# An attention and feed-forward kernel: the row maxima turned by VectorE and sent through DRAM, the next batch prepared in single score banks, and the rows of q and k laid out in another order

## The edit

Five things change. The maxima of a unit are turned by VectorE (a transpose in blocks of 32 x 32) instead of by TensorE; GpSimd splits them, and they are stored to DRAM and loaded from it into the rows of `qx`; TensorE and ScalarE have no part in it. The next batch is prepared in eight pieces of one score bank each, which ScalarE copies to SBUF and GpSimd splits, instead of four pieces of two maxima banks each, split by ScalarE and VectorE. The pieces of batch 1 start in the 13 steps ahead of the second pass. The columns of `wqk` are put in the order (element, j, group, side), so that stores of q and k cover all 128 partitions; q is stored in three copies per half (parts 0, 1, 0) instead of four, and `qx` and `kx` are filled by four transfers of 16 rows per unit instead of two of 32. All of k of batch 0 is stored before its first load, where group 0 went ahead. The butterflies are issued in groups of five operations between the splits; ScalarE copies the rows of ones in `kx` that VectorE used to write. The diff, cut to its core:

```diff
-PREP = {9: "xt", 11: "k", 13: "q", 15: "v"}
-
-
-def prepared(s):
-
-    if s // BATCH + 1 < B and s % BATCH in PREP:
-        return PREP[s % BATCH], s // BATCH + 1
+PIECES_OF_BATCH = (("xt", 0), ("xt", 1), ("k", 0), ("k", 1), ("v", 0), ("v", 1), ("q", 0), ("q", 1))
+PIECE_STEPS = (10, 12, 14, 17, 19, 21, 23, 26)
+FIRST_PIECE_STEPS = (3, 5, 7, 9, 11, LEAD + 1, LEAD + 3, LEAD + 5)
+NPIECES = len(PIECES_OF_BATCH)
+
+
+def piece_at(c):
+
+    if c < LEAD + 10:
+        return FIRST_PIECE_STEPS.index(c) if c in FIRST_PIECE_STEPS else None
+    b, local = (c - LEAD) // BATCH + 1, (c - LEAD) % BATCH
+    if 2 <= b < B and local in PIECE_STEPS:
+        return (b - 1) * NPIECES + PIECE_STEPS.index(local)
...
-    q_dram = nc.dram_tensor("q_parts", (B, 2, NG, 2, PARTS, PARTS, D, 2, QH), FP32, kind="Internal").ap()
+    q_dram = nc.dram_tensor("q_parts", (B, 2, NG, 2, PARTS + 1, D, 2, QH), FP32, kind="Internal").ap()
     k_dram = nc.dram_tensor("k_parts", (B, NG, 2, PARTS, D, 2, N), FP32, kind="Internal").ap()
+    m_dram = nc.dram_tensor("m_rows", (UNITS, PARTS, 32, 4, 32), FP32, kind="Internal").ap()
...
-            def store_k(b, g0, g1, done):
+            def store_k(b):
                 for i in range(PARTS):
-                    sp.wait_ge(part1_ready if i == 0 else part2_ready, parts_of(b, 0))
-                    sp.dma_start(k_dram[b, g0:g1, :, i].rearrange("g s e j t -> (g s) (e j) t"),
-                                 qkp[g0 * 32:g1 * 32, 1, i, :].bitcast(FP32)).then_inc(done, 16)
-
-            def store_q(b, half, g0, g1, done):
-                for i in range(PARTS):
-                    sp.wait_ge(part1_ready if i == 0 else part2_ready, parts_of(b, 1 + half))
-                    for rep in range(PARTS):
-                        sp.dma_start(q_dram[b, half, g0:g1, :, i, rep].rearrange("g s e j t -> (g s) (e j) t"),
-                                     qkp[g0 * 32:g1 * 32, 0, i, half * QH:(half + 1) * QH].bitcast(FP32)
-                                     ).then_inc(done, 16)
+                    if b == 0:
+                        sp.wait_ge(part1_ready if i == 0 else part2_ready, parts_of(0))
+                    elif i == 0:
+                        sp.wait_ge(piece_split, splits_before(piece_of("k", b, 1) + 1))
+                    sp.dma_start(k_dram[b, :, :, i].rearrange("g s e j t -> (e j) (g s) t"),
+                                 qkp[:, 1, i, :].bitcast(FP32)).then_inc(k_stored, 16)
+
+            def store_q(b, half):
+                for n in range(PARTS + 1):
+                    if b == 0:
+                        sp.wait_ge(part2_ready if n == 1 else part1_ready, parts_of(1 + half))
+                    elif n == 0:
+                        sp.wait_ge(piece_split, splits_before(piece_of("q", b, half) + 1))
+                    sp.dma_start(q_dram[b, half, :, :, n].rearrange("g s e j t -> (e j) (g s) t"),
+                                 qkp[:, 0, n % 2, half * QH:(half + 1) * QH].bitcast(FP32)
+                                 ).then_inc(q_stored[half], 16)
 
             def load_k(b, g):
                 for side in range(2):
-                    sp.dma_start(side_rows(kx, PROD, side)[:, g].rearrange("r j t -> r (j t)").bitcast(FP32),
-                                 k_dram[b, g:g + 1, side].rearrange("o i e j t -> o (i e) (j t)")
-                                 .to_broadcast([PARTS, PARTS * D, 2 * N])).then_inc(k_loaded[g], 16)
+                    for rep in range(PARTS):
+                        r0 = side * HALF + rep * PARTS * D
+                        sp.dma_start(kx[r0:r0 + PARTS * D, g].rearrange("r j t -> r (j t)").bitcast(FP32),
+                                     k_dram[b, g, side].rearrange("i e j t -> (i e) (j t)")).then_inc(k_loaded[g], 16)
 
             def load_q(b, half, g):
                 for side in range(2):
-                    sp.dma_start(side_rows(qx, PROD, side)[:, g].rearrange("r j t -> r (j t)").bitcast(FP32),
-                                 q_dram[b, half, g, side].rearrange("i r e j t -> (i r e) (j t)")
-                                 ).then_inc(q_loaded[g], 16)
+                    for rep in range(PARTS):
+                        r0 = side * HALF + rep * PARTS * D
+                        sp.dma_start(qx[r0:r0 + PARTS * D, g].rearrange("r j t -> r (j t)").bitcast(FP32),
+                                     q_dram[b, half, g, side, rep:rep + PARTS].rearrange("i e j t -> (i e) (j t)")
+                                     ).then_inc(q_loaded[g], 16)
...
-                sp.wait_ge(m_copied, u + 1)
+                sp.wait_ge(m_part2, u + 1)
+                for i in range(PARTS):
+                    sp.dma_start(m_dram[u, i].rearrange("c a r -> a c r"), mparts[:, u % 2, i, :].bitcast(FP32)
+                                 ).then_inc(m_stored, 16)
+                sp.wait_ge(m_stored, MLOAD * (u + 1))
                 for side in range(2):
-                    sp.dma_start(qx[side * HALF + SROWS:side * HALF + ROWS, u % NG]
-                                 .rearrange("i j t -> i (j t)").bitcast(FP32),
-                                 mrow[side * MCOLS // 2:(side + 1) * MCOLS // 2, :]).then_inc(m_loaded[u % 2], 16)
+                    sp.dma_start(m_rows(u, side), m_of_side(u, side)).then_inc(m_loaded[u % 2], 16)
...
-            store_k(0, 0, 1, first_k)
-            sp.wait_ge(first_k, KST)
+            store_k(0)
+            sp.wait_ge(k_stored, KST)
             load_k(0, 0)
-            store_k(0, 1, NG, k_stored)
-            store_q(0, 0, 1, NG, q_stored[0])
             load_unit(1)
             load_unit(2)
             load_unit(3)
-            store_q(0, 1, 0, NG, q_stored[1])
+            store_q(0, 1)
...
-                if u % (2 * NG) == 2 and b < B:
-                    store_k(b, 0, NG, k_stored)
-                    store_q(b, 0, 0, NG, q_stored[0])
-                    store_q(b, 1, 0, NG, q_stored[1])
+                if u % (2 * NG) == 4 and b < B:
+                    store_k(b)
+                    store_q(b, 0)
+                    store_q(b, 1)
...
+            def split_piece(n):
+                (kind, half), b = PIECES_OF_BATCH[n % NPIECES], n // NPIECES + 1
+                if kind == "xt":
+                    return
+                pool.wait_ge(piece_read, n + 1)
+                new = fresh[:, n % 2, :]
+                if kind == "v":
+                    nc.gpsimd.tensor_tensor(
+                        vst[:, b % 2, 4 * half:4 * half + 4, :, :, 0:D].rearrange("p t g h c -> p t (g h) c"),
+                        new.rearrange("p (t h c) -> p t h c", h=H, c=D),
+                        bv[:, :].rearrange("p (h c) -> p h c", c=D).unsqueeze(1).to_broadcast([P, 4, H, D]),
+                        ALU.add).then_inc(piece_split, 1)
+                    return
+                w = "qk".index(kind)
+                pool.wait_ge(k_stored, KST * b)
+                for h in range(2):
+                    pool.wait_ge(q_stored[h], QST * b)
+                cols = slice(half * QH, (half + 1) * QH)
+                nc.gpsimd.tensor_copy(qkp[:, w, 0, cols], new).then_inc(piece_part1, 1)
+                pool.wait_ge(piece_part1, 4 * (b - 1) + 2 * (kind == "q") + half + 1)
+                nc.gpsimd.tensor_tensor(qkp[:, w, 1, cols], new, qkp[:, w, 0, cols].bitcast(FP32), ALU.subtract
+                                        ).then_inc(piece_split, 1)
+
+            def split_m(u):
+                pool.wait_ge(mchain, CH * (u + 1))
+                if u > 1:
+                    pool.wait_ge(m_stored, MLOAD * (u - 1))
+                nc.gpsimd.tensor_copy(mparts[:, u % 2, 0, :], mt[:, :]).then_inc(m_part1, 1)
+                pool.wait_ge(m_part1, u + 1)
+                nc.gpsimd.tensor_tensor(mparts[:, u % 2, 1, :], mt[:, :], mparts[:, u % 2, 0, :].bitcast(FP32),
+                                        ALU.subtract).then_inc(m_part2, 1)
+
+            bf_done = 0
+            for c in range(TOTAL + 1):
+                if c % STEPS == 0 and c > 0:
+                    split_m(c // STEPS - 1)
+                if piece_at(c) is not None:
+                    split_piece(piece_at(c))
+                if c == LEAD + 2:
+                    pool.wait_ge(exp_scores, 1)
+                    load_stage(0)
+                    load_stage(1)
+                    pool.wait_ge(w_ffn_loaded, 16 * N_FFN_W)
+                    pool.wait_ge(setup_copied, 2)
+                if c > 2 * STEPS and 2 <= c % STEPS < 7 and bf_done < BF_STEPS - 2:
+                    butterfly_step(bf_done)
+                    bf_done += 1
+                for b in range(2, B):
+                    if c == (b - 1) * BATCH - 3 * STEPS + 7:
+                        batch_xn(b)
+            assert bf_done == BF_STEPS - 2
...
+            for n in range(PARTS + 1):
+                act.wait_ge(part2_ready if n == 1 else part1_ready, parts_of(1))
+                act.dma_start(q_dram[0, 0, :, :, n].rearrange("g s e j t -> (e j) (g s) t"),
```

(204 more changed lines are left out.)

113 lines of the change are left out of this document (41 added, 72 removed).

## What the kernel has to compute

```python
def block(x):                          # x: (4, 1024, 128) float32
    x = x + layernorm(attention(layernorm(x)))
    return x + layernorm(ffn(layernorm(x)))

def attention(x):                      # 16 heads, head size 8
    q, k, v = split(x @ W_qkv + b_qkv, 3, axis=2)
    energy = einsum('bqhe,bkhe->bqhk', q, k)          # 1024 x 1024 for each head
    attn = softmax(energy, axis=-1) / sqrt(128)
    return einsum('bihv,bvhd->bihd', attn, v).reshape(B, N, E) @ W_out + b_out

def ffn(x):                            # hidden size 512, two butterflies of 9 stages
    h = butterfly(x @ W_exp + b_exp, up_weights)
    h = butterfly(gelu(h + up_bias, approximate=False), down_weights)
    return h @ W_con + b_con + down_bias
```

## Where the time went without the edit

| | before |
|---|---|
| time, median of three runs | 937.1 us |
| the profiled execution: its time, its span | 939.06 us, 937.3 us |
| mean granted TensorE clock | 0.939 |
| PE busy | 790.5 us, 84% |
| DVE busy | 739.7 us, 79% |
| ACT busy | 644.6 us, 69% |
| POOL busy | 214.5 us, 23% |
| DMA, moved | 50.38 MB |
| first pass: `mx<-ps`, 512 reductions | 625.3 us, 1225 ns each |
| `pr<-ps`, 1024 exponentials | 556.0 us, 595 ns each |
| TensorE's wait for the first `kx<-k_parts` | 21.1 us, once |
| TensorE's wait for `qx<-mrow` | 10.4 us, once |
| TensorE's waits for ScalarE's exponentials | 67.7 us, 107 times |

### One profiled run, no edit

The page is one execution under the profiler, slowest core; times in us unless marked ns, Lnnn a source line. Parts: engine busy times, 40 slices in busy tenths (PEclk is TensorE's granted clock), DMA queues, the critical chain, the costliest instruction groups (busy, mean ns, idle before and its releaser), DMA issues.

```text
span 937.3 us, 17293 instructions
## 1 busy us (share of the span) xinstructions
PE 790.5 (84%) x6596; PEld 319.8 (34%) x6596; DVE 739.7 (79%) x994; ACT 644.6 (69%) x1216; POOL 214.5 (23%) x232
## 2 busy tenths in 40 slices
PE   4154987988999889999999889989989999899995
PEld 2021323333333333333333323333333333345874
DVE  5884867899888768888888678888888888736763
ACT  2001855777888757888887578788788888876774
POOL 5221999997000300000000000000000000012664
PEclk9555988999999989999999889999999999999998
DMA  4223112533111002211110013011100000001101
GB/s 137 105 87 120 61 46 83 174 127 104 42 39 39 16 16 83 84 33 41 41 41 16 13 29 135 13 46 44 43 30 16 16 17 16 20 26 34 49 22 46
DMA packets 26836, 50.38 MB, mean 54 GB/s; under 512 B 3331, under 2 KB 13828, under 8 KB 25734
## 3 DMA queue, kind: packets, MB, share of 16 engines
q1 hardware_dynamic: 22934, 38.66, 13.2%
q0 software_dynamic: 2592, 9.44, 3.0%
q10 hardware_dynamic: 1232, 1.20, 0.4%
HBM read 31.73 MB, written 17.04 MB: 52 GB/s over the span
## 4 chain that ended last, share of the span: by engine, by line
PE 73%; ACT 8%; DVE 6%; issue 6%; DMA 5%; SPq 1%; POOL 1%; ACTq 0%; POOLq 0%; DVEq 0%
PE ps L1033 27%; PE ps L1015 25%; PE ps L1003 11%; ACT pr L633 7%; DVE mx L764 3%; PE ps L1166 2%; PE ps L1160 2%; DMA q_parts<-qkp 1%; PE ps L1056 1%; DMA qx<-q_parts 1%; DMA qx<-mrow 1%; SPq L313 1%; DMA k_parts<-qkp 1%; DVE qkp L797 1%; PE ps L1102 1%
## 5 line engine op out<-in xcount | busy, mean ns | idle before, releaser
L764 DVE TENSOR_REDUCE mx<-ps 128x2 f32<-128x1024 f32 x512 | 625.3, 1225 | 128.8 <-PE ps L1003 122.5
L633 ACT ACTIVATE pr<-ps 128x512 f32<-128x512 f32 x1024 | 556.0, 595 | 133.4 <-PE ps L1015 133.4
L1015 PE MATMUL ps<-qx,kx 64*128 64x512 f32 x1024 | 260.8, 495 | 78.3 <-ACT pr L633 67.7
L1033 PE MATMUL ps<-pr,vst 128*9 128x256 f32 (+1 forms) x3840 | 319.0, 405 | 0.0
L1003 PE MATMUL ps<-kx,qx 62*128 62x512 f32 x1024 | 230.4, 426 | 44.1 <-DMA kx<-k_parts 21.1
L1015 PEld LDWEIGHTS ps<-qx,kx 64*128 64x128 f32 x1024 | 109.6, 186 | 312.8 <-ACT pr L633 259.4
L1003 PEld LDWEIGHTS ps<-kx,qx 62*128 62x128 f32 x1024 | 114.5, 198 | 60.3 <-DVE mx L764 21.5
L516 POOL TENSOR_TENSOR ve<-mv,eps_c 128x8 f32<-128x8 f32 (+1 forms) x17 | 3.5, 204 | 531.5 <-DVE mv L873 525.4
L1033 PEld LDWEIGHTS ps<-pr,vst 128*9 128x9 f32 x3840 | 57.2, 88 | 173.1 <-issue 106.7
L619 ACT COPY osb<-ps 128x512 f32<-128x512 f32 x32 | 18.7, 585 | 38.1 <-PE ps L1033 38.1
L599 ACT COPY mrow<-ps 32x128 f32<-32x128 f32 x32 | 8.1, 254 | 51.4 <-PE ps L1042 51.3
(11 more groups left out here) (101 smaller groups left out, 376.0 us busy)
## 6 DMA issues: line engine op xcount, KB each, us to landing
kx<-k_parts SPq DMA_DIRECT2D x32, 256.0 KB
qx<-q_parts SPq DMA_DIRECT2D x62, 128.0 KB, 3.1
q_parts<-qkp SPq DMA_DIRECT2D x28, 256.0 KB
wst<-L_ffn_up_weights POOLq DMA_DIRECT2D x9, 512.0 KB, 4.3
wst<-L_ffn_down_weights POOLq DMA_DIRECT2D x9, 512.0 KB, 4.7
k_parts<-qkp SPq DMA_DIRECT2D x6, 512.0 KB
o_sums<-osb SPq DMA_DIRECT2D x128, 18.0 KB
o_in<-o_sums SPq DMA_DIRECT2D x16, 144.0 KB
```

Source lines behind the costliest of these rows:

```text
L633: nc.scalar.activation(pr[:, 2 * (s % 2) + n // 2, n % 2, :], ps[:, SCORE_BANKS[scores.place("s", s, n)], :], ACT.Exp).then_inc(exp_done, 1)
L764: nc.vector.tensor_reduce(mx[:, c // STEPS % 2, :, c % STEPS, k], ps[:, MAX_BANKS[maxima.place("max", c, k)], :], AX.X, ALU.max).then_inc( ...
L1015: nc.tensor.matmul(ps[:, SCORE_BANKS[scores.place("s", s, 2 * j + side)], :], side_rows(kx, ROWS, side)[:, g, j, kt * P:(kt + 1) * P], sid ...
L1033: last = nc.tensor.matmul(ps[32 * h:32 * h + VW, 5, t], vst[:, b % 2, kt, g, h, :], pr[:, 2 * (s % 2) + h // 2, h % 2, t], start=(kt == 0) ...
```

## Forecast, written ahead of the run

In steady attention ScalarE, VectorE and TensorE share the load, so ordinary steps have little to give. Sum: 937 - 18 (start) - 29 (preparation) - 7 (hand-over) = 883; with transfer collisions 887 us, range 864 to 915.

## Measured

The kernel now needs 6.5% less time.

The changed kernel takes 875.09 us (median of four runs, 874.79 to 875.86) and the kernel before 935.99 us (931.62 to 937.17): a ratio of 0.9346, with a 95% interval of 0.9324 to 0.9368. That is about 61 us less; the spans of the two profiled executions differ by 64.0 us (937.3 and 873.3).

The account below looks back on a forecast made before the run.

Parts of the forecast that it names:

- the preparation of the next batch: Preparing each next batch: TensorE no longer stopped by VectorE's pass, 8 to 11 us back per batch, 29 us in all.
- the start: Before the first exponential: shorter stores and m leaving during the 13 steps ahead bring it near 68 instead of 86 us, 18 less.
- the hand-over of m: Each of 31 units: TensorE's turn, ScalarE's 0.25 us copy and a ring place go, 0.2 to 0.3 us each, 7 us.
- collisions of transfers: Allowance for some transfers colliding, which moved the forecast from the sum of 883 to 887 us.
- VectorE's extra pass over a pair of maxima banks: In the preparation: a pass of 1.21 us, with reductions before and after it, would no longer stop TensorE.
- a clock of 0.50 behind it: In the three preparations: a clock of 0.50 after the stops, part of the 13 us missing each time.
- missing instructions of ScalarE: In each of the three preparations: about 20 ScalarE instructions missing, 13 us.
- The rival: m's two trips queue behind q and k on the same queue; units stall 2 to 3 us, about 955 us; slower 0.09.
- the five steps that are free: In the hand-over: m's two DRAM trips, about 8 us in quiet stretches, fit into five steps of 2.7 us.

## Afterwards

### Why the prediction was right, and where its sizes were off

The forecast was 887 us with a range of 864 to 915; 875.09 us was measured. The direction was right, and so were the three places where the time would come from: the preparation of the next batch, the start, and the hand-over of m. A run with batch 1 prepared in its regular places instead of ahead, otherwise the changed kernel, took 876.7 us and separates the three: they gave 30.6, 17.9 and 15.5 us, where 29, 18 and 7 were forecast. So the term that was mis-sized is the hand-over of m, by 8.5 us. The 4 us that were added for collisions of transfers were not needed either: behind the start TensorE waits for no transfer in the changed kernel.

**The main cause: the preparation of the next batch costs about half or less of what it did.** Over ordinary units it cost 22.0, 15.3 and 16.9 us before (batches 1, 2, 3) and costs 7.8, 7.9 and 7.9 with all three in regular places: 30.6 us less, about half of the 62.8 us by which that kernel's span is shorter. In the changed kernel itself batches 2 and 3 cost 7.8 us each, and about 7 us of batch 1 lie in the start. The prediction named VectorE's extra pass over a pair of maxima banks and a clock of 0.50 behind it, and the runs bear that out. With the changed kernel's pieces put back into pairs of maxima banks, still copied by ScalarE and split by GpSimd, a batch cost 6.8 us and the kernel took 874.6 us. With the preparations of the kernel before at those same places, VectorE splitting as before, a batch cost 14.2 us. Neither the layout of q and k nor the path of m, in which these two kernels also differ, explains it: with the layout alone changed batches 2 and 3 cost 15.2 and 17.9 us, and in the changed kernel with the old path of m 8.6 and 7.4. So it is not the single score bank that matters, nor the distance of the places, but who empties the bank. VectorE is filled with reductions of 1225 ns that TensorE needs; for k and q its pass of about 1275 ns comes on top, and TensorE stands behind both for 2.4 us. Behind such a stop, at 351 us in the kernel with the places far apart, the granted clock was 0.50 (1.2 GHz) and the eight products with v took 0.97 instead of 0.55 us. What stays of each preparation, about 7 us, is about as much as TensorE's own work for it, 1.9 us each for k, q and v and about 1 us for the transposes.

**The preparation term came out near its size because two errors cancel.** It was 8 to 11 us per batch, 29 in all; the three gave 14.2, 7.4 and 9.0. All three batches were taken to cost the same, about 20 missing instructions of ScalarE or 13 us. Batches 2 and 3 do miss 20 (42 instead of 62 in 40 us), but batch 1 misses 27 (66 instead of 93, from 120 to 180 us), at a mean granted clock of 0.86. Of its 22.0 us, 2.2 lie in two units behind the preparation. Butterflies on GpSimd ran beside it, but they ran beside batch 1 in its regular places too (GpSimd busy for 19 of 50 us, against 56 of 60 before), where it cost 7.8 us at a clock of 1.00. What made batch 1 dearer than the others before is not isolated further.

**The start was sized at 18 us, which was right for the start alone.** With batch 1 in its regular places the first exponential came at 69.1 us, 17.2 us earlier than before, where 68 was forecast. The forecast left out that the changed kernel also puts five pieces of batch 1 among the reductions ahead, at a granted clock of 0.50: with them the first exponential comes at 73.6 us and the end of unit 0 only 10.6 us earlier than before. The mechanism was right: with the new layout of q and k alone, the first exponential came at 74.4 us (86.3 before) and the kernel took 926.0 us. The q store in the chain fell from 13.86 us before to 5.18 in the changed kernel. In the stretch from 20 to 40 us the mean busy share of the DMA engines rose from 0.29 to 1.01 and the rate from 103 to 178 GB/s with the layout alone (1.02 and 199 in the changed kernel). The Trainium skill, "DMA: Bandwidth & Descriptors", section "Why a DMA increments its semaphore by 16 and not by 1", has a copy use the largest number of engines, up to 16, that divides the outermost sizes of both sides; the old stores of q and k in the start (head group 0, then groups 1 to 3) had 2 and 6 there, the new ones have 16. The trace agrees with that rule as far as the share goes, 0.29 against 1.01; the number of engines of one store was not read. The reductions ahead began at 39.9 us, behind 10.6 us of ScalarE's copies of ones. Moving these copies behind gave 2.5 us (872.6 us) and not more, since the load of q ended only at 35.9 us there.

**The hand-over of m was sized at 0.2 to 0.3 us per unit, 7 us in all; it gave 0.5 us per unit, about 15.5 us. This is the step that was off.** An ordinary unit of eight steps went from 22.2 to 21.7 us. With the whole path of m put back (TensorE's turn, ScalarE's copy, VectorE's split, one transfer), it was 22.2 again, the first `osb` copy came 4.1 us later, and the kernel took 893.7 us. The prediction counted about one of the two instructions; the turn takes 0.28 us and the copy 0.25, and the unit loses as much as both together. In the kernel before, the pair of score products behind the turn comes 1.73 us after the pair in front of it, where 1.25 us is usual, and it waits there for an exponential of ScalarE. That this comes from the place that m takes in the ring of three score banks is read from the trace and not isolated by a run.

**The rival, that m's two trips through DRAM would queue behind q and k and stop each unit, did not come about.** TensorE waits for no transfer of m in the changed kernel. In one unit the store is issued at 87.2 us and the load at 89.8, so the first trip takes 2.6 us of the five steps that are free (five of eight steps in 21.7 us, 13.6 us); the landing of the second trip was not read. The danger was real for the old layout: when the stores of k and q of the kernel before went out two units later, TensorE waited for m four times, 25.6 us in all, and the kernel took 954.5 us. With the new layout, the stores at that same unit and the old path of m, it waited once, 3.1 us in the start.

### What to carry to other kernels

A pass that empties a PSUM bank holds up whatever the engine that does it is needed for, so its cost is not its own duration: give it to the engine with slack, even as a copy on one engine and a split on a second, and ask only then which bank it sits in. A step that borrows a place of a short ring once per round can cost as much as its instructions on all engines together, even where each engine seems to have room for its own; look in the chain for the one place per round where it leaves the busiest engine. When work is moved ahead of a stage, count it in the stage that it moves into: here batch 1 took from the start what it spared the units. When a path gets longer but starts earlier, compare the longer trip with the steps that are free, and check what shares its queue at that moment.

### What the runs showed of the hardware that was not expected

Small VectorE instructions on SBUF stretch beside GpSimd. In the kernel before, the cast and the subtraction that split m (128 x 16) take 165 ns nearly always, but up to 1809 and 1476 ns while GpSimd runs its butterflies. All casts of that line in the kernel before (ns min/median/max, first and last start us):

```profile
L779 DVE CAST mparts<-negm x32: 164/165/1809, 66.8 to 816.9; 128x16 fp32r<-128x16 f32 x32
```

and the timeline of one stretch of it, VectorE and GpSimd:

```profile
160.12 1.81 DVE L779 CAST mparts<-negm 128x16 fp32r<-128x16 f32 x1
...
162.98 0.53 DVE L781 TENSOR_TENSOR mparts<-negm,mparts 128x16 fp32r<-128x16 f32 x1
...
160.34 3.15 POOL L472 TENSOR_TENSOR bf_t<-up_y,wst 128x512 f32<-128x512 f32 x2
```

The cast ends at 161.9 us, halfway through the two GpSimd products, about where the first of them ends; the subtraction behind it starts at 162.98 us and ends at 163.51, where the second ends at 163.49. The reductions beside it keep their 1.23 us. The Trainium skill, "SBUF — State Buffer", section "Who interferes with whom", describes a pair of ports that GpSimd shares with VectorE and that one instruction can hold for its whole length; a cast can take the pair, an instruction with two SBUF inputs needs its read side, and a reduction never does. The trace agrees with that: 1809 ns against 165 for the cast, 1476 against 165 for the subtraction, 1.23 us unchanged for the reductions. TensorE's turn of m waited for this split, which fits the units of 23.2 and 23.4 us beside the butterflies before, where ordinary ones took 22.2; that link is read from the trace (4.4 us of such waits, four times) and no run isolates it. In the changed kernel the 32 transposes of m on VectorE take 200 to 211 ns each, with no long one among them, and GpSimd does the split itself.
